# Norm roots of the combination and mamba stage on ACT and DVE instead of POOL

**Profile.** One profiled execution on the slowest core, in us unless ns is written; L12 is line 12 of the kernel. 1 busy time (PEld: TensorE's weight loads), 2 busy tenths in 40 slices (PEclk: granted clock), 3 DMA queues, 4 the chain that ended last, 5 costly groups with the idle time before them and its releaser, 6 DMA issues. The chain is left out here.

```text
span 1897.8 us, 30011 instructions
## 1 busy us (share of the span) xinstructions
PE 1453.4 (77%) x9624; PEld 1086.2 (57%) x9624; DVE 1270.5 (67%) x2666; ACT 1059.4 (56%) x2657; POOL 681.2 (36%) x688
## 2 busy tenths in 40 slices
PE   3699638965997136946999999999999999985790
PEld 3599613444997126934555555555555555555790
DVE  5665357656653665543888888888888888884551
ACT  5366425443665343643666666666666676664460
POOL 0386377002873744361122222222222222220526
PEclk8699858976999557956999999999999999995795
DMA  6122411010222223210000000000000000001223
GB/s 205 34 70 72 148 38 37 1 48 21 70 73 51 69 57 101 64 49 3 1 1 1 1 1 1 1 1 1 1 1 1 1 1 1 1 1 45 56 57 90
DMA packets 75497, 70.02 MB, mean 37 GB/s; under 512 B 12320, under 2 KB 67632, under 8 KB 75088
## 3 DMA queue, kind: packets, MB, share of 16 engines
q1 hardware_dynamic: 62032, 40.82, 7.0%
q0 software_dynamic: 13312, 27.29, 6.3%
HBM read 42.89 MB, written 25.17 MB: 36 GB/s over the span
## 5 line engine op out<-in xcount | busy, mean ns | idle before, releaser
L626 POOL DMA_INDIRECT m_xg<-xn_rows,m_row_of x224 | 253.0, 1129 | 378.3 <-POOLq L461 274.5
L670 ACT ACTIVATE m_hid<-m_h_ps,m_wb 128x128 f32<-128x128 f32 x896 | 255.7, 369 | 133.7 <-PE m_h_ps L696 133.2
L644 DVE COPY m_wb<-l_experts 128x1156 f32 x224 | 188.1, 842 | 166.3 <-DVE m_ys L656 154.6
L696 PE MATMUL m_h_ps<-m_xg_t,m_wb 128*128 128x128 f32 x1792 | 243.8, 280 | 1.8 <-ACT m_xg_t L664 1.0
L704 PE MATMUL m_y_ps<-m_wb,m_hid 128*128 128x128 f32 x1792 | 238.4, 276 | 1.4 <-ACT m_hid L670 1.4
L696 PEld LDWEIGHTS m_h_ps<-m_xg_t,m_wb 128*128 128x128 f32 x1792 | 224.2, 197 | 3.8 <-issue 2.6
L704 PEld LDWEIGHTS m_y_ps<-m_wb,m_hid 128*128 128x128 f32 x1792 | 219.5, 193 | 2.1 <-ACT m_hid L670 2.1
L1478 DVE SCALAR_TENSOR_TENSOR pa_a<-pa_s_ps,pa_decay 128x1024 f32<-128x1024 f32 (+1 forms) x192 | 193.9, 1037 | 8.2 <-PE pa_s_ps L1696 8.2
L1574 ACT ACTIVATE pa_a<-pa_a 128x1024 f32<-128x1024 f32 (+1 forms) x192 | 168.6, 909 | 45.3 <-DVE pa_a L1478 38.0
L1696 PE MATMUL pa_s_ps<-pa_q_t,pa_k_t 64*128 64x512 f32 (+3 forms) x1024 | 178.9, 466 | 1.9 <-ACT pa_k_t L1607 1.3
L1552 POOL TENSOR_TENSOR pa_y_rstd<-pa_sq_sum,pa_head_eps 128x8 f32<-128x8 f32 x64 | 13.5, 211 | 446.8 <-DVE pa_sq_sum L1518 446.8
(11 more groups left out here) (272 smaller groups left out, 2800.5 us busy)
## 6 DMA issues: line engine op xcount, KB each, us to landing
y_slots<-m_ys SPq DMA_DIRECT2D x224, 64.0 KB, 1.5
l_experts<-in_l_experts_dram SPq DMA_DIRECT2D x2, 4624.0 KB, 15.3
xn_rows<-m_nm_xn SPq DMA_DIRECT2D x24, 256.0 KB, 2.3
m_xg<-xn_rows,m_row_of POOLq DMA_INDIRECT x224
stream<-in_x_dram SPq DMA_DIRECT2D x8, 256.0 KB, 5.4
m_yl<-y_slots,m_slot_of POOLq DMA_INDIRECT x128, 2.5
xn_rows<-m_cm_xn SPq DMA_DIRECT2D x8, 256.0 KB, 2.2
out_dram<-stream SPq DMA_DIRECT2D x8, 256.0 KB, 2.4
```

What stands on the lines that cost most here:

```text
L626: pool.indirect_dma_start(xg[j % R][:, :], None, net.xn_rows, bass.IndirectOffsetOnAxis(ap=row_of[:, j:j + 1], axis=0)).then_inc(gathered[ ...
L644: c["w_ready"].by(dve.tensor_copy(wb[j % W_RING][:, :], flat(experts.weights[:, bass.ds(e, 1), :])))
L670: last = act.activation(hid[j % 2][:, k, :], h_ps[j % 2][:, k, :], ACT.Gelu, bias=wb[j % W_RING][:, B1_AT + k:B1_AT + k + 1])
L696: last = pe.matmul(h_ps[j % 2][:, k, :], wb[j % W_RING][:, k * P:(k + 1) * P], xg_t[j % 2][:, :], start=True, stop=True, skip_group_check= ...
```

**Old kernel.**

| what | value |
|---|---|
| median of 3 runs | 1901.0 us (1896.96 to 1901.1) |
| profiled execution | 1899.54 us, its span 1897.8 us |
| mean granted TensorE clock | 0.867 |
| busy share PE, DVE, ACT, POOL | 77%, 67%, 56%, 36% |
| busy in 225 to 402 us: PE, DVE, ACT, POOL | 118.49, 95.80, 61.80, 86.89 us of 177 |

**Task.**

```python
mean = out.mean(axis=-1, keepdims=True)                  # out: what the first mixture combined
var = ((out - mean) ** 2).mean(axis=-1, keepdims=True)
out = (out - mean) * jax.lax.rsqrt(var + LN_EPS) * gamma + beta
x = x + 0.5 * out
...
m = jnp.mean(x, axis=axis, keepdims=True)                # _layernorm(x), input of mamba
v = jnp.var(x, axis=axis, keepdims=True)
xn = (x - m) / jnp.sqrt(v + eps)
...
xp, z = jnp.split(xn @ w_in, 2, axis=-1)
xc = silu(causal_conv(xp, conv_w) + conv_b)
h = h * 0.9 + 0.1 * (xt @ w_B);  y = h @ w_C             # scan over the sequence
x = x + (y * silu(z)) @ w_out
```

**Patch.** The stage takes the class of norms that the other stages use: `root` on ACT takes the square root, `finish` on DVE the reciprocal and the shift. POOL's `factor` calls and the two constants for them go, and POOL's loop becomes one run of gathers. `chain` and `normalise` are the same in both classes.

```diff
-        out_ln, in_ln = Halves(net, "mo", ctx), Halves(net, "mi", ctx)
+        out_ln, in_ln = RootHalves(net, "mo", "mb", ctx), RootHalves(net, "mi", "mb", ctx)
...
@@ gpsimd
-                done = TOP_K * TB
-                fetch(0, done)
+                fetch(0, TOP_K * TB)
...
-                for ln in (out_ln, in_ln):
-                    pool.memset(ln.minus_half[:, :], -0.5).then_inc(padded, 1)
-                pool.wait_ge(padded, 6)
-                for s in range(first, B):
-                    if there(s + 4):
-                        in_ln.factor(pool, c, s + 4)
-                    share = TOP_K * TB + (2 if s > first else 0)
-                    fetch(done, done + share // 2)
-                    if there(s + 5):
-                        out_ln.factor(pool, c, s + 5)
-                    fetch(done + share // 2, done + share)
-                    done += share
+                pool.wait_ge(padded, 4)
+                fetch(TOP_K * TB, TOP_K * NT)
@@ vector
                     if there(s - 1):
                         add(s - 1)
+                    if there(s + 4):
+                        out_ln.finish(dve, c, s + 4)
+                    if there(s + 3):
+                        in_ln.finish(dve, c, s + 3)
                     if there(s):
                         scan(s)
@@ scalar
                     if there(s + 1):
                         silu_c1(s + 1)
+                    if there(s + 4):
+                        out_ln.root(act, c, s + 4)
+                    if there(s + 3):
+                        in_ln.root(act, c, s + 3)
                     if there(s + 4):
                         rows = mixed[:, tiles_of(s + 4), :]
                         out_ln.normalise(act, c, s + 4, rows, rows)
```

More of the change, by code:

```diff
@@ L809, in combine_mamba @@
         for ln in (out_ln, in_ln):
-            for n in Halves.NAMES.split():
+            for n in RootHalves.NAMES.split():
                 c[f"{ln.name}_{n}"] = Tally(net.sem(f"mb_{ln.name}_{n}", ctx))
@@ L925, in _ @@
                 last.then_inc(folded, 1)
-                dve.wait_ge(padded, 6)
+                dve.wait_ge(padded, 4)
                 for s in range(first, B + 1):
@@ L974, in _ @@
                 act.wait_ge(held.loaded, held.to_load)
-                act.wait_ge(padded, 6)
+                act.wait_ge(padded, 4)
                 for s in range(first, B):
@@ L1038, in _ @@
                 pe.wait_ge(folded, 1)
-                pe.wait_ge(padded, 6)
+                pe.wait_ge(padded, 4)
                 for s in range(first, B):
```

**Estimate beforehand.** The prediction took POOL to pace the mamba stage, with TensorE the limit once the gathers are over. At most 20 us gained, less about 5 for table loads and DVE's wait, saves 15 us: 1886 us, within 1877 to 1896 us.

**Effect.** The edit saved 0.68% of the run time.

| | before | after |
|---|---|---|
| median | 1900.39 us (4 runs, 1896.96 to 1901.1) | 1886.69 us (4 runs, 1885.92 to 1887.72) |
| ratio after to before | | 0.9932, 95% interval 0.992 to 0.9945 |
| profiled execution, its span | 1899.54, 1897.8 us | 1885.92, 1884.2 us |
| stage: first gather issued to end of its last matmul | 178.9 us | 164.8 us |
| of that, up to the issue of the last gather | 102.5 us | 82.4 us |

The kernel became 13.7 us faster, and the stage alone is 14.1 us shorter (386.17 - 221.36 us after, 400.94 - 222.05 before). Nothing else moved by much. The same stretches as in the earlier trace rows, now of the kernel after, with 305 to 325 us added; columns as there, and the last three are the granted TensorE clock as a share of full speed, the busy share of the DMA engines and the GB/s that they moved.

A forecast was written before the change was run, and what follows sets the result against it.

The forecast's parts named there:

- the sum: Whole kernel: 20 us gained less about 5 us of new cost, 15 us saved, giving 1886 us.
- the new cost: ACT and DVE in the mamba stage: table loads and DVE's new wait at each step's head, 2 to 5 us.
- POOL sets the pace of the stage: Mamba stage, 245 to 325 us: POOL busy over 16 us in every 20, gathers 0.30 us apart, no slack.
- The last gather 20 us sooner: POOL's gathers: without factor pairs and the variance wait, the last is issued near 306 us in place of 324.5.
- The count of twelve pairs: POOL: twelve factor pairs at 1.2 to 2.1 us each stand between gathers and delay the last gather.
- the wait for the first variance: POOL, before the last gather: 3.48 us of waiting, counted in the some 20 us of delay.
- A ceiling of 20 us, from TensorE's idle time while the filling stays: TensorE, 245 to 402 us: about 39 us idle, 15 of filling and 4 of emptying stay, about 20 can go.
- The filling: Pipeline start on TensorE: some 15 us of its idle time, claimed to stay after the change.
- Table loads and DVE's new wait cost 2 to 5 us, most of the loads being hidden in ACT's waits for the projections: ACT, seven steps: 14 loads of 1.28 us, 18 us, mostly hidden in waits for z_ps; 2 to 5 us count.
- The other side, 3 us more in each of nine steps: DVE and ACT waits plus table loads lengthen TensorE's path, 27 us, giving 1908 us; slower by over 0.3%: chance 0.06.

**Why the prediction was right.**

It said 1886 us, and 1886.69 was measured. The engine that paced the stage was named rightly; but the gain was limited in another way than the sum had it, and the new cost lay elsewhere and was somewhat larger. Step by step:

**POOL sets the pace of the stage: right.** The main cause of the gain is that POOL's own time, in an engine without slack, was taken out of the stage's path. With the factors left on POOL in their places, and only the power replaced by a product that is 0.8 us shorter (the root is left out), the last gather went out 7.4 us sooner, the stage was 7.7 us shorter and the kernel took 1891.4 us in place of 1898.7 on the same chip. The path had two branches, and the prediction spoke of only one. It counted how late the gathers were; but factors stood behind gathers in POOL's order too, and ACT had waited some 20 us while a variance lay ready for POOL, 7.8 us of it for batch 5 alone. When the factors were moved off POOL while POOL did the same work on a tile that nobody reads, the kernel took 1891.63 us in place of 1898.81 on the same chip, about half of the gain, and the stage was 5.7 us shorter than before; there too the last gather was somewhat sooner (99.2 us after the first, against 102.5), since POOL no longer waits for the first variance. The other half came only when POOL's work was really gone. So both branches seem to carry some of it; the exact split is not settled, because a factor cannot be late in POOL's order without the gathers behind it being late too.

**The last gather 20 us sooner: right in size.** It was issued 102.5 us after the first one before, and 82.4 and 84.4 us in two profiles after. The count of twelve pairs was wrong by one; eleven stand ahead of the last gather. They and the wait for the first variance made up 18.4 us. The rest of the first profile's 20 us are gathers that happened to last 1.8 us less in all.

**A ceiling of 20 us, from TensorE's idle time while the filling stays: the size is near, the account is not right.** The filling did not stay: the first projection came 3.6 us sooner after the first gather. And idle time was not all that could go: of the stage's 14.1 us, 9.3 were idle time of TensorE, and 4.8 were shorter matmuls, with a mean granted clock over the stage of 0.80 in place of 0.76. The prediction put the clock at nothing without a reason. No run separates what the clock alone is worth, as denser work and a higher clock came together. With the table loads away too, the stage was 19.8 us shorter than before (159.1 against 178.9 us), of which 14.9 were idle time and 4.9 shorter matmuls. That this comes near 20 us does not show a limit, since two projections were still 18.8 us apart there, where TensorE's own pace is 12.3.

**Table loads and DVE's new wait cost 2 to 5 us, most of the loads being hidden in ACT's waits for the projections: this step missed the place, and the size by a little.** The number of loads was right, seven for Sqrt and seven for Silu. With Sqrt replaced by a Copy of the same size, which leaves the root out and 13 of the 14 loads with it, the kernel took 1878.78 us, 5.8 to 7.9 us less than the changed kernel in its two measurements (1884.6 and 1886.69), and the stage was 3.9 to 5.7 us shorter than in its two profiles. So of 16.7 us of loads some 6 counted, and most were indeed hidden. But ACT's waits for the projections could not hide them: already in the old kernel these were only 4 waits of 16.1 us in all, and in the changed one they are 4 of 7.9 us:

```profile
ACT mb_xc L953 <- PE mb_z_ps L1010: 16.1, 4, 6.1
ACT mb_xc L946 <- PE mb_z_ps L1007: 7.9, 4, 6.1
```

What hid loads were waits for DVE, for the variance in the early steps and for the gate (12.7 us in 6 waits) in the later ones. In one of the early steps ACT still waited 1.99 us after its load:

```profile
284.45 1.28 ACT L258 ACT_TABLE_LOAD   x1
287.72 0.20 ACT L258 ACTIVATE mb_mo_tmp<-mb_mo_tmp 128x4 f32<-128x4 f32 x1 [1.99 <-DVE mb_mo_tmp L224]
```

A step later, ACT's timeline shows no wait before either load or behind it:

```profile
300.23 0.72 ACT L960 ACTIVATE mb_xc<-mb_conv,mb_conv_b 128x512 f32<-128x512 f32 x1 [0.31 <-DVE mb_conv L888]
300.97 1.28 ACT L258 ACT_TABLE_LOAD   x1
302.27 0.20 ACT L258 ACTIVATE mb_mo_tmp<-mb_mo_tmp 128x4 f32<-128x4 f32 x1
302.38 0.19 ACT L258 ACTIVATE mb_mi_tmp<-mb_mi_tmp 128x4 f32<-128x4 f32 x1
302.91 1.65 ACT L240 ACTIVATE m_mixed<-m_mixed,mb_mo_tmp 128x128 f32<-128x128 f32 x4 [0.34 <-DVE mb_mo_tmp L265]
304.47 1.63 ACT L240 ACTIVATE mb_xn<-stream,mb_mi_tmp 128x128 f32<-128x128 f32 x4
306.12 1.28 ACT L946 ACT_TABLE_LOAD   x1
307.41 0.69 ACT L946 ACTIVATE mb_xc<-mb_z_ps,mb_conv_b 128x512 f32<-128x512 f32 x1
```

And DVE's timeline shows who pays for the first of the two loads. In the same step it idles for the root, and scan, combination and gate of the step all stand behind it:

```profile
302.50 0.18 DVE L263 RECIPROCAL mb_mo_tmp<-mb_mo_tmp 128x4 f32<-128x4 f32 x1 [1.71 <-ACT mb_mo_tmp L258]
302.80 0.17 DVE L263 RECIPROCAL mb_mi_tmp<-mb_mi_tmp 128x4 f32<-128x4 f32 x1
303.08 1.21 DVE L898 TENSOR_TENSOR_SCAN mb_state<-mb_keep,mb_taken 16x512 f32<-16x512 f32 x1
304.22 2.27 DVE L860 SCALAR_TENSOR_TENSOR m_mixed<-mb_yl,m_weight,m_mixed 128x128 f32<-128x128 f32 x8
```

Between 285 and 325 us DVE is busy 17.33 and 17.61 us of every 20, so a wait of 1.3 to 1.7 us at the head of a step is hardly made good within it. The long waits that the old kernel's ACT had, behind the first, were for POOL's factors, 45.2 us in five; what is left of them in the changed kernel are 15.0 us in four waits for DVE's variance, so they could take up few of the loads. The cost of the Sqrt loads and that of the Silu loads were not measured apart. With both gone DVE's wait for the root fell from 7.4 to 2.0 us, which fits the stage's gain and points to the Sqrt load.

**The other side, 3 us more in each of nine steps:** it did not come. DVE's wait for the root was 7.4 us in all, 1.7 at most, and of the seven distances between projections only one grew, that from batch 4 to 5, from 12.3 to 14.1 us, while the first two fell from 18.1 and 16.4 to 12.3 and 13.3.

That the sum came within 1 us of the measurement is in part luck. The 20 us were worked out from idle time alone. With the loads gone too, only 14.9 us of idle time went, and 4.9 us of shorter matmuls at a higher clock made up for the rest. The loads and DVE's wait for the root together cost about 6 us, where the sum had 5.

**What to carry to other kernels.**

When an engine without idle time feeds the others over a stretch, time taken off it there is likely to come back nearly in full: with 0.8 us less for each of 11 factors, 8.9 us in all, the stage was 7.7 us shorter. Its order can cost as well as its time: with POOL as busy as before and only the factors taken out of its order, the kernel was already 7.2 us faster. A sum that counts an engine's idle time should also look at its clock: 4.8 of the stage's 14.1 us were shorter matmuls. Before a cost is called hidden in another engine's waits, ask who causes those waits; if it is the engine that the change relieves, they may shrink with it, as ACT's waits for the factors did, from 45.2 us to 15.0. And gathers that share an engine with small operations that wait for other engines need to run ahead: with 8 gathers per step instead of 10, and no more work in all, the kernel took 1911.32 us, since POOL and DVE waited 8.8 and 8.6 us for each other in one round after another.

**What the runs showed of the hardware.**

A switch of ACT between Silu and Sqrt took 1.28 us for the load, and the next activation, where it had nothing else to wait for, started 0.01 to 0.02 us after its end: in the step at 300 us the Silu ends at 300.95 us and the root starts at 302.27 us, 1.32 us later. The Trainium skill, "ScalarE: Activation LUTs", section "What ACT_TABLE_LOAD costs", states about 1283 ns for the load and about 1380 ns more for a drain, 2.66 us per switch. The trace agrees with the first figure, and shows no second one here; the measurement decides.

Removing 13 of the 14 loads, 16.7 us of ACT's time, gave back 3.9 to 5.7 us of the stage. On POOL a power of four elements per partition took 1.00 to 1.50 us and a product of the same size mostly 0.20 us, at most 0.76; with a product in place of the power the gaps of 11 factors shrank by 8.9 us and the last gather moved by 7.4 us. An indirect gather held POOL for 0.94 us in most cases, and the next one started 0.30 us later.
